# A hybrid block on one core: the softmax in two parts of queries, and one written order behind the linear attention

## The chip, the core and the metric

The kernel runs on one core of one Trainium2 chip. The metric is device time in microseconds (us), as the median of the runs. The engines are TensorE (PE: matmul, with its weight loads as PEld), VectorE (DVE), ScalarE (ACT), GpSimd (POOL) and SyncE (SP, which issues the transfers). Each engine takes its own instructions in order; between engines there are only semaphores, which one instruction raises and another waits for.

## The reference, cut to what matters

Everything is float32. x has T = 1024 tokens of D = 256. Four residual steps follow one another:

```
x = x + linear_attention(layernorm(x))   # 16 heads of 128, 4 key/value heads, rotary, decay, wo
x = x + moe(layernorm(x))                # 8 experts, top 2, gelu; every expert is computed, gates weigh them
x = x + softmax_attention(layernorm(x))  # 16 heads of 16, rotary, causal, q/k/v biases, wo
x = x + moe(layernorm(x))                # the same weights again
```

The linear attention passes a state (128 x 128 per head) from each chunk of tokens to the next. The MoE takes 8 logits, keeps the two largest with softmax shares, and sums gate x gelu(x W_e + b_e) over the experts, followed by an output projection. The softmax attention is causal over all 1024 tokens.

## The kernel before

**Tiles.** Tokens are worked in NC = 8 chunks of 128 rows. PSUM has 8 banks of 128 x 512 floats; `two_banks` are pairs of them. Products that need full precision are split in a high and a low part, three products each (`project_parts`, L877 to L883).

**The loop over the chunks** (`step1`, on every engine, called by `pipeline`). In one step the norm of chunk s, the linear attention of chunk s-1 and the first MoE of chunk s-2 run together, their instructions interleaved by hand on every engine. Chunk 0's linear attention thus stands without experts, chunks 1 to 7 stand with the experts of chunks 0 to 6, and the MoE of chunk 7 (`LAST`) is done behind the loop. On TensorE an expert product (`expert`, L989) stands behind the attention product (`attend`, L955) and ahead of the state product (`state_sums`, L946), whose bank VectorE's state update (`advance`, L1324) sets free.

**The preparation of the softmax** (`step2`): chunk by chunk the norm (VectorE), its transposes, the q, k and v projections, biases, the rotation (products on VectorE and GpSimd), a stack of high and low parts (`q_stack`, `k_stack`), four groups of transposes (`turn_stack`, L1073), and the copies to `qT_all` and `kT_all` (`keep`), half of them on ScalarE (L769), half on VectorE (L1470).

**The softmax** (`softmax_order`, L276). The heads are worked in NG = 4 groups of 4, and inside a group in two halves of 512 queries. Each group has 20 score pieces of which only the row maxima are read (`score_max`, `read_max`); the maxima are transposed (`turn_maxima`) and sent by small transfers into spare rows of `qT_all`, so that the second scoring (`score_exp`, 20 pieces) comes out with the maximum subtracted. Then ScalarE takes the exponential (`exponentials`, L815, four buffers `exps`), GpSimd clears what lies in the future (`clear_future`), TensorE forms the weighted sums (`weigh`, 12 a group, in bank 7), and these are copied, transposed and divided (`divide`). The maxima run ahead of the exponentials by `LEAD` pieces. Score pieces take the bank pairs 0, 1, 2 in turn; bank 6 holds the transposes.

**The last stage** (`step4`): per chunk the output projection of the softmax, the residual, and the second MoE, in a pipeline of four steps. Its first two steps are put into the last group of the softmax (`AHEAD`), the others follow when all groups are done.

Of the kernel before, what the change touches and what calls it, by code (L numbers as in the profile page):

```python
# [5 lines left out]
P = 128  # L6
# [25 lines left out]
HALF = T // W  # L32


class Norm:


    def __init__(self, name, sb, sem, split):
# [3 lines left out]
        self.rstd = sb(f"{name}_rstd", [P, 1], F32)  # L42
        self.xn = sb(f"{name}_xn", [P, D], F32)
# [13 lines left out]
def hybrid_block(nc, x, wqT, wkvT, woT, router_w, expert_w, out_w, qkvbT, wobT, qkv_b, expert_b, out_b, wob_b,  # L57
# [14 lines left out]
    with ctx:  # L72
# [16 lines left out]
        halves_f = sb("halves_f", [P, 2, 2, P], F32)  # L89
# [11 lines left out]
        gelus = sb("gelus", [P, E, D], F32)  # L101
# [17 lines left out]

        wq_high = early("wq_high", [P, KD, H * DH], F32R)  # L120
# [35 lines left out]
        v_tok = sb("v_tok", [P, NC, D], F32)  # L156
        v_group = sb("v_group", [P, 2, NC, GB, 32], F32)
        max_part = sb("max_part", [P, GB, HALF * NC], F32)
        max_all = sb("max_all", [P, 2, 2, NC], F32)
        max_halves = sb("max_halves", [P, 4, 2, HALVES, NC], F32R)  # L160
        maxT = sb("maxT", [P, P], F32)
        middle = ExitStack()

        def mid(name, shape, dt):
            return middle.enter_context(nc.sbuf_tensor(name, shape, dt))

        qk_lin = mid("qk_lin", [P, 2, HB, DB], F32)
        qk_cos = mid("qk_cos", [P, 2, HB, DB], F32)
        qk_sin = mid("qk_sin", [P, 2, HB, DB], F32)
        qk_rot = mid("qk_rot", [P, 2, HB, DB], F32)  # L170
        q_stack = mid("q_stack", [P, HB, STACK, DB], F32R)
        k_stack = mid("k_stack", [P, HB, STACK, DB], F32R)
        middle.close()
        exps = sb("exps", [P, EXPS, 2, W], F32)
        o_rows = sb("o_rows", [P, 2, W], F32)
        o_den = sb("o_den", [P, HALF, W // P, GB], F32)
        o_tok = sb("o_tok", [P, NC, HB, DB], F32)
        o_now = sb("o_now", [P, D], F32)
# [32 lines left out]
        stackT_done, stackT_read_act, stackT_read_dve = (  # L211
            sem("stackT_done"), sem("stackT_read_act"), sem("stackT_read_dve"))
        max_scored, max_read, max_step, max_staged, max_turned, maxT_ready, aux_ready = (
            sem("max_scored"), sem("max_read"), sem("max_step"), sem("max_staged"), sem("max_turned"),
            sem("maxT_ready"), [[sem(f"aux_ready_{g}_{p}") for p in range(2)] for g in range(NG)])
# [3 lines left out]
        values_moved, den_ready = sem("values_moved"), sem("den_ready")  # L219
        o_read, o_turned, o_ready = sem("o_read"), sem("o_turned"), sem("o_ready")  # L220
        tok_ready = sem("tok_ready")
# [10 lines left out]
              for g in range(HKV)],  # L232
# [7 lines left out]
            (mask_loaded, [(halves_f[rows, i], src.rearrange("(a p) k -> p a k", a=2))  # L240
                           for i, src in enumerate((identity, mask_qk)) for rows in (slice(0, P // 2), slice(P // 2, P))]),
# [6 lines left out]
        all_loaded = {signal: 16 * len(group) for signal, group in loads + [(soft_loaded, late_loads)]}  # L248
# [6 lines left out]
        max_pieces = [(p, tiles) for p in range(2) for tiles in (  # L255
            [[(0, 0), (4, 1)], [(1, 0), (5, 1)]] + [[(t, 0)] for t in range(2, NC)] + [[(6, 1)], [(7, 1)]])]

        exp_pieces = [(f, kb, pairs) for f in range(HALF) for kb in range((f + 1) * W // P) for pairs in (
            [[0, 1]] if (f + 1) * W - kb * P <= W // 2 else [[0], [1]])]
        quads = [(f, kb) for f in range(HALF) for kb in range((f + 1) * W // P)]  # L260
        NM, NE, NQ = len(max_pieces), len(exp_pieces), len(quads)
        LEAD = NM + 4
        TURN_LAG, WEIGH_LAG, OUT_LAG = 2, 2, 2
        AHEAD = (14, 18)

        def max_span(t, f):

            n = min(W, (t + 1) * P - f * W)
            return f * W, n, f * W + n == (t + 1) * P
# [6 lines left out]
        def softmax_order():  # L276

            slots, due = [], []

            def later(at, *slot):  # L280
                due.append((at, slot))
# [1429 lines left out]
```

## Time and profile before

| | us |
|---|---|
| median of 3 runs (638.8 to 642.03) | 639.07 |
| profiled execution: time | 638.96 |
| profiled execution: span, first to last instruction | 637.5 |
| TensorE busy | 561.3 (88%) |
| VectorE busy | 395.5 (62%) |
| ScalarE busy | 260.2 (41%) |
| GpSimd busy | 226.9 (36%) |
| mean granted clock of TensorE, share of 2.4 GHz | 0.943 |

Busy times are of the whole span; they are averages over stages with different limits. By stage of the span: the loop until about 327 us, the preparation of the softmax until about 404, the softmax until about 561, the last stage until the end. TensorE's granted clock has two levels, 1.2 and 2.4 GHz; a stage's figure is the mean share of 2.4.

### The profile page before, as it was taken

What the parts mean: (1) busy time and instruction counts of PE and PEld (TensorE: products, weight loads), DVE (VectorE), ACT (ScalarE), POOL (GpSimd) and SP (SyncE); (2) the same over time, 40 slices, a digit from 0 to 9 for tenths busy, and PEclk for the clock granted to TensorE, in tenths of its full rate; (3) what the DMA queues carried; (4) which work ended last, traced back from release to release, by engine and by line L of the source; (5) the groups of instructions that cost most, each with busy time, mean ns of one, the idle gap of its engine ahead of it and who ended that gap; (6) DMA issues with size and microseconds to landing.
All of it is one profiled execution on the core that took longest, in us unless ns stands there. A gap on an engine that the chain in (4) does not pass through costs nothing.

```text
span 637.5 us, 9733 instructions
## 1 busy us (share of the span) xinstructions
PE 561.3 (88%) x3056; PEld 378.8 (59%) x3056; DVE 395.5 (62%) x843; ACT 260.2 (41%) x489; POOL 226.9 (36%) x364
## 2 busy tenths in 40 slices
PE   4799999999999999999977876888898978689995
PEld 3467676776867768677755544544343423368883
DVE  4756556465564655656346787797787840168885
ACT  4545434244242342431412333115565667334542
POOL 2607236072260631616315445002121221346652
PEclk9999999999999999999989799557999998799998
DMA  8920000000000000000300000000000000000000
GB/s 274 389 110 1 1 1 2 1 0 0 0 0 0 0 0 0 0 0 0 117 1 1 0 1 1 1 3 2 2 3 2 2 3 1 1 1 17 8 17 25
DMA packets 8126, 15.69 MB, mean 25 GB/s; under 512 B 1568, under 2 KB 5280, under 8 KB 7584
## 3 DMA queue, kind: packets, MB, share of 16 engines
q1 hardware_dynamic: 8096, 15.31, 6.8%
q8 instruction: 17, 0.28, 0.2%
q14 instruction: 13, 0.11, 0.1%
HBM read 14.12 MB, written 1.05 MB: 24 GB/s over the span
## 4 chain that ended last, share of the span: by engine, by line
PE 66%; DVE 11%; ACT 6%; POOL 6%; issue 6%; DMA 2%; SPq 2%; DVEq 0%; POOLq 0%; ACTq 0%
PE banks L974 9%; PE banks L880 7%; PE banks L882 7%; PE banks L881 7%; PE banks L1187 5%; ACT exps L823 5%; PE banks L961 5%; PE banks L944 4%; PE banks L874 4%; PE banks L963 4%; PE banks L952 4%; DVE max_part L1552 3%; PE banks L1168 3%; PE banks L1144 2%; PE banks L936 2%
## 5 line engine op out<-in xcount | busy, mean ns | idle before, releaser
L1552 DVE TENSOR_REDUCE max_part<-banks 128x2 f32<-128x768 f32 (+2 forms) x80 | 87.3, 1116 | 19.1 <-PE banks L1154 14.0
L823 ACT ACTIVATE exps<-banks 128x1024 f32<-128x1024 f32 (+1 forms) x80 | 71.7, 939 | 44.8 <-PE banks L1168 44.6
L702 ACT ACTIVATE gelus<-biased 128x512 f32<-128x512 f32 x64 | 40.1, 629 | 87.1 <-DVE biased L1368 86.4
L595 POOL TENSOR_SCALAR_AFFINE_SELECT exps<-exps 128x256 f32<-128x256 f32 (+1 forms) x48 | 23.4, 495 | 132.3 <-ACT exps L823 132.3
L1368 DVE TENSOR_TENSOR biased<-banks,expert_bias 128x512 f32<-128x512 f32 x64 | 44.4, 729 | 26.4 <-PE banks L882 24.7
L974 PE MATMUL banks<-wo_sb,oT 128*128 128x256 f32 x256 | 59.0, 379 | 0.0
L1144 PE MATMUL banks<-kT_all,qT_all 64*128 64x384 f32 (+3 forms) x192 | 43.3, 476 | 15.0 <-ACT exps L823 11.1
L464 POOL TENSOR_SCALAR moe_var<-moe_mv 128x1 f32<-128x1 f32 x16 | 4.4, 276 | 145.2 <-DVE moe_mv L1264 145.2
L880 PE MATMUL banks<-expert_high,moe_xnT 128*128 128x512 f32 x128 | 55.1, 430 | 0.4 <-DVE biased L1368 0.4
L974 PEld LDWEIGHTS banks<-wo_sb,oT 128*128 128x128 f32 x256 | 47.6, 190 | 9.7 <-issue 3.8
L481 POOL TENSOR_TENSOR q_rot<-rot_c,rot_s 128x512 f32<-128x512 f32 x32 | 42.4, 1326 | 29.9 <-DVE rot_c L1278 28.9
L882 PE MATMUL banks<-expert_high,moe_xnT_low 128*128 128x512 f32 x128 | 50.6, 395 | 0.0
L881 PE MATMUL banks<-expert_low,moe_xnT 128*128 128x512 f32 x128 | 50.4, 394 | 0.0
L1331 DVE SCALAR_TENSOR_TENSOR state<-state,banks 128x128 f32<-128x128 f32 x112 | 24.7, 282 | 36.7 <-PE banks L963 34.4
L1187 PE MATMUL banks<-exps,v_group 128*32 128x512 f32 (+3 forms) x384 | 43.0, 523 | 2.2 <-POOL exps L595 1.5
L1379 DVE SCALAR_TENSOR_TENSOR mixed<-gelus,gates,mixed 128x256 f32<-128x256 f32 x96 | 41.9, 485 | 2.1 <-ACT mixed L711 1.9
L690 ACT COPY oT<-banks 128x512 f32<-128x512 f32 x32 | 18.8, 587 | 58.0 <-PE banks L963 53.6
L1168 PE MATMUL banks<-qT_all,kT_all 64*128 64x512 f32 (+3 forms) x192 | 38.1, 434 | 3.4 <-DMA qT_all<-maxT 2.8
L1321 DVE TENSOR_TENSOR prob<-banks,intra_sb 128x512 f32<-128x512 f32 x32 | 22.1, 692 | 28.9 <-PE banks L944 28.9
L1277 DVE TENSOR_TENSOR rot_s<-banks,sina_sb 128x512 f32<-128x512 f32 x40 | 27.5, 689 | 17.8 <-PE banks L882 17.6
L1144 PEld LDWEIGHTS banks<-kT_all,qT_all 64*128 64x128 f32 x192 | 21.2, 228 | 28.9 <-ACT exps L823 18.4
L963 PEld LDWEIGHTS banks<-qT,state 128*128 128x128 f32 x224 | 29.4, 192 | 13.4 <-issue 13.4
(158 smaller groups left out, 1194.9 us busy)
## 6 DMA issues: line engine op xcount, KB each, us to landing
wq_raw<-in_wqT SPq DMA_DIRECT2D x4, 512.0 KB, 7.7
expert_raw<-in_expert_w SPq DMA_DIRECT2D x1, 2048.0 KB, 13.5
wo_sb<-in_woT SPq DMA_DIRECT2D x1, 2048.0 KB, 13.7
wkv_raw<-in_wkvT SPq DMA_DIRECT2D x2, 512.0 KB, 5.0
intra_sb<-in_intra SPq DMA_DIRECT2D x1, 1024.0 KB, 8.9
expert_bias<-in_expert_b SPq DMA_DIRECT2D x1, 1024.0 KB, 14.1
out<-xs SPq DMA_DIRECT2D x8, 128.0 KB, 1.7
xs<-in_x SPq DMA_DIRECT2D x1, 896.0 KB, 10.8
```

What stands on the lines that cost most here:

```text
L481: pool.tensor_tensor(q_rot[:, b, :], rot_c[:, slot, :], rot_s[:, slot, :], ALU.add).then_inc(q_added, 1)
L823: act.activation(exps[:, e % EXPS, :, 0:n * len(pairs)], two_banks[homes["exp", g, i][0]][:, :, 0:n * len(pairs)], ACT.Exp).then_inc(exp_d ...
L880: pe.matmul(ps, L.xnT[:, k, :], high[:, k, :], start=(k == 0), stop=False)
L881: pe.matmul(ps, L.xnT[:, k, :], low[:, k, :], start=False, stop=False)
L882: last = pe.matmul(ps, L.xnT_low[:, k, :], high[:, k, :], start=False, stop=(k == KD - 1))
L963: last = pe.matmul(ps[:, h * P:(h + 1) * P], state[:, g * GR + h, :], qT[:, g % 2, h * P:(h + 1) * P], start=False, stop=(h == GR - 1))
L974: last = pe.matmul(bank[LIN["y"]][:, 0:D], oT[:, h, :], wo_sb[:, h, :], start=(h == 0), stop=(h == H - 1))
L1144: last = pe.matmul(ps[:, h, at:at + n], qT_all[rows, pair, t * P:(t + 1) * P], kT_all[rows, pair, k0:k0 + n], start=(at == 0), stop=not di ...
L1168: last = pe.matmul(ps[:, h, c * n:(c + 1) * n], kT_all[rows, pair, kb * P:(kb + 1) * P], qT_all[rows, pair, q0:q0 + n], start=True, stop=True)
L1187: last = pe.matmul(bank[7][32 * h:32 * h + 32, q0 - f * W:q0 - f * W + n], v_group[:, g % 2, kb, h, :], exps[:, (NE * g + i) % EXPS, h % 2 ...
L1368: dve.tensor_tensor(biased[:, j % 2, :], bank[banks[j]][:], expert_bias[:, j * W:(j + 1) * W], ALU.add).then_inc(expert_read, 1)
L1552: dve.tensor_reduce(dst, src, AX.X, ALU.max).then_inc(max_read, 1)
```

## The change

1. **The loop.** `linear_chunks` takes the place of `pipeline`: with EARLY = 4, the linear attention of chunks 1 to 3 runs without experts, that of chunks 4 to 7 with the experts of chunks 0 to 3. Inside the loop `mix_two` and the sums of experts 2 and 3 come earlier, and `gelus` has half its buffers, so the third and fourth gelu of a chunk wait for sums of the first two.
2. **Behind the loop** there is one list of 1138 slots (`order_text`). Every engine walks it in that order and takes the slots that are its own; `@n` is the PSUM bank, and a slot that takes a bank waits until what stood there before has been read. The list holds the MoE of chunks 4 to 7, the softmax preparation of all chunks, the softmax, the output projections and the second MoE.
3. **The softmax** has the half of the queries as its outer loop: all four groups for queries 0 to 511, then all four for 512 to 1023. The maxima of a pair of heads go out per half (16 units, 64 transfers in place of 32 of twice the size); two short pieces are read by two reductions.
4. **What moves between engines:** behind the loop the normalising goes from VectorE to ScalarE (`scale_and_shift`), for which GpSimd makes a shift (`deviation`); all `keep` copies are ScalarE's.
5. **What falls away:** GpSimd's moves of the values into groups (`move_values`) and its copies of the outputs (`o_now`): `v_all` holds 16 values and a one for each head and is used as it is.
6. **Loads:** the masks' four transfers are issued when the linear attention of all chunks is done.

The diff, cut to its core (`gelu` and `wait` have unchanged lines around the marks):

```diff
+EARLY = 4
+VALUE = DB + 1
+TILES = W // P
...
-        gelus = sb("gelus", [P, E, D], F32)
+        gelus = sb("gelus", [P, E // 2, D], F32)
...
+        mask_loads = [(halves_f[rows, i], src.rearrange("(a p) k -> p a k", a=2))
+                      for i, src in enumerate((identity, mask_qk)) for rows in (slice(0, P // 2), slice(P // 2, P))]
...
+        def unit_tiles(f):
+            if f == 0:
+                return [[(0, 0), (1, 0)], [(2, 0)], [(3, 0)]]
+            return [[(t, 0)] for t in range(TILES, NC)] + [[(4, 1), (5, 1)], [(6, 1)], [(7, 1)]]
+        max_pieces = [(u, tiles) for u in range(HALF * PAIRS) for tiles in unit_tiles(u // PAIRS)]
+        exp_pieces = [(f, g, kb, pairs) for f in range(HALF) for g in range(NG) for kb in range((f + 1) * TILES)
+                      for pairs in ([[0, 1]] if (f + 1) * W - kb * P <= W // 2 else [[0], [1]])]
+        quads = [(f, g, kb) for f in range(HALF) for g in range(NG) for kb in range((f + 1) * TILES)]
...
+            stats4 casts0 base4 moments4 stats5 rsqrt4 soft_stats0 soft_moments0 soft_stats1 pads0 normalize4
+            moments5 turn_norm4@0 stats6 copy_norm4 low_norm4 route4@0 expert16@1 logits4 choose4 locate4 name4
+            rsqrt5 soft_rsqrt0 normalize5 expert17@2 bias16 shares4 moments6 gelu16 stats7 soft_normalize0
+            soft_moments1 soft_stats2 expert18@3 bias17 gelu17 soft_turn0@4 rsqrt6 bias18 mix_two4 expert19@5
...
+            read_max5 score_max7@2 soft_normalize6 soft_turn6@6 stage1 score_exp0@0 soft_copy6 low11 exponent0
...
+            clear76 rsqrt10 gelu32 score_exp77@2 score_exp78@4 expert33@6 exponent77 expert34@1 bias33 exponent78
...
+            expert40@1 exponent79 stats11 soft_base4 bias39 moments11 route10@0 mix_two9 clear79 expert41@6 logits10
...
+            mix_two15 base15 gelu62 mix61 mix62 gelu63 mix63 turn_mixed15@5 copy_mixed15 project15@5 residual15
...
+        def read_order():
+            slots, homes, held = [], {}, {}
+            for token in order_text.split():
+                name, _, at = token.partition("@")
+                kind = name.rstrip("0123456789")
+                slot = kind, int(name[len(kind):])
+                slots.append(slot)
+                if at:
+                    before = []
+                    for b in range(int(at), int(at) + (2 if kind in PAIR_OF_BANKS else 1)):
+                        if b in held and held[b] not in before:
+                            before.append(held[b])
+                        held[b] = slot
+                    homes[slot] = int(at), before
...
+        PAIR_OF_BANKS = ("score_max", "score_exp")
+        NARROW = ("turn_norm", "route", "turn_mixed", "project", "soft_turn", "v", "turn_out", "out")
+        slots, homes = read_order()
+        max_order = [n for kind, n in slots if kind == "score_max"]
+        def home(*slot):
+            first = homes[slot][0]
+            if slot[0] in PAIR_OF_BANKS:
+                return two_banks[first // 2]
+            return bank[first][:, 0:D] if slot[0] in NARROW else bank[first]
...
+        def linear_chunks(eng, step):
+            step(0, None, None)
+            step(1, 0, None)
+            if EARLY < NC - 1:
+                with eng.Fori(2, NC - EARLY + 1) as i:
+                    step(i, i - 1, None)
+            for k in range(EARLY):
+                lin = NC - EARLY + k
+                step(lin + 1 if lin < NC - 1 else None, lin, k)
...
+            sp.wait_ge(lin_res, NC)
+            for dst, src in mask_loads:
+                sp.dma_start(dst, src).then_inc(mask_loaded, 16)
...
+            def place_maxima(u):
+                f, pair = divmod(u, PAIRS)
+                sp.wait_ge(maxT_ready, u + 1)
+                for h in range(2):
+                    for half in range(HALVES):
+                        row = h * P // 2 + AUX + half
+                        src = 32 * (u % 2) + (h * HALVES + half) * TILES
+                        sp.dma_start(qT_all[row:row + 1, pair, f * W:(f + 1) * W].bitcast(F32),
+                                     maxT[src:src + TILES, :]).then_inc(aux_ready[u], 16)
...
+            def deviation(n, L):
+                alone(pool, L.s_mv, n + 1)
+                pool.tensor_scalar(L.var[:], L.mv[:, 1:2], EPS, None, ALU.add).then_inc(L.s_var, 1)
+                pool.wait_ge(L.s_var, n + 1)
+                wait(pool, L.s_xn, n)
+                pool.tensor_tensor(L.rstd[:], L.var[:], minus_half[:], ALU.pow).then_inc(L.s_rstd, 1)
+                pool.wait_ge(L.s_rstd, n + 1)
+                pool.tensor_scalar(L.shift[:], L.mv[:, 0:1], L.rstd[:], -1.0, ALU.mult, ALU.mult).then_inc(L.s_shift, 1)
...
             def gelu(n, j):
                 act.wait_ge(expert_read, 4 * n + j + 1)
-                if j:
-                    wait(act, mix_step, MIX * n - (MIX - 2 * j))
-                act.activation(gelus[:, 2 * j:2 * j + 2, :].rearrange("p e d -> p (e d)"), biased[:, j % 2, :],
+                if j < 2:
+                    wait(act, mix_step, MIX * (n - 1) + 4 + 2 * j)
+                elif j == 2:
+                    act.wait_ge(mix_first, 2 * (n + 1))
+                else:
+                    act.wait_ge(mix_step, MIX * n + 2)
+                pair = 2 * (j % 2)
+                act.activation(gelus[:, pair:pair + 2, :].rearrange("p e d -> p (e d)"), biased[:, j % 2, :],
                                ACT.Gelu_apprx_tanh).then_inc(gelu_done, 1)
...
+            def keep(n, k):
+                act.wait_ge(stackT_done, 4 * n + k + 1)
+                pairs = slice(k % 2 * PAIRS // 2, (k % 2 + 1) * PAIRS // 2)
+                act.copy((kT_all if k // 2 else qT_all)[:, pairs, chunk_cols(n)],
+                         home("stack", 4 * n + k)[:].rearrange("p (h t) -> p h t", t=P)).then_inc(stack_read, 1)
...
+            def scale_and_shift(n, c, L, first):
+                act.wait_ge(L.s_shift, n - first + 1)
+                wait(act, L.s_xT, n)
+                act.activation(L.xn[:], xs[:, c, :], ACT.Identity, scale=L.rstd[:], bias=L.shift[:]).then_inc(L.s_xn, 1)
...
+            def take_home(kind, n):
+                for slot in homes[kind, n][1]:
+                    pe.wait_ge(*released(slot))
+                return home(kind, n)
```

## Rows read from the trace of the kernel before

**Rows 1.** Stages: start:end length, busy PE PEld DVE ACT POOL (xcount), PEclk, DMA, GB/s.
```profile
46.12:288.91 242.79, 239.22 (x1106) 176.21 (x1105) 136.31 (x342) 90.55 (x211) 92.82 (x126) 1.00 0.00 0
327.10:403.65 76.55, 55.37 (x246) 38.39 (x247) 54.38 (x111) 24.92 (x48) 34.71 (x50) 0.85 0.00 1
403.65:437.14 33.49, 27.63 (x174) 15.00 (x174) 30.18 (x34) 5.36 (x7) 2.16 (x5) 0.50 0.01 1
446.41:477.59 31.18, 26.89 (x270) 12.50 (x267) 24.53 (x31) 19.05 (x24) 6.41 (x13) 1.00 0.01 2
518.57:561.37 42.80, 30.94 (x219) 12.73 (x215) 5.22 (x17) 24.99 (x32) 10.80 (x22) 0.88 0.01 1
561.37:627.14 65.77, 65.55 (x329) 54.05 (x330) 55.85 (x168) 29.89 (x66) 39.88 (x89) 1.00 0.04 13
577.88:586.53 8.65, 8.65 (x46) 7.22 (x45) 7.76 (x25) 4.05 (x10) 5.52 (x12) 1.00 0.05 17
361.69:368.40 6.71, 5.24 (x30) 3.60 (x29) 5.59 (x13) 2.84 (x6) 3.30 (x4) 1.00 0.00 0
```

**Rows 2.** TensorE timeline, loop: start us, us, instruction, count [idle before].
```profile
248.41 0.58 PE L880 MATMUL banks<-wkv_high,lin_xnT 128*128 128x512 f32 x1
...
288.91 0.58 PE L880 MATMUL banks<-wkv_high,lin_xnT 128*128 128x512 f32 x1
```

**Rows 3.** TensorE timeline in one period of the last stage.
```profile
584.99 1.03 PE L874 MATMUL banks<-wob_sb,oT_b 128*128 128x256 f32 x4
585.86 1.03 PE L874 MATMUL banks<-out_w_sb,mixedT 128*128 128x256 f32 x4
586.53 0.36 PE L880 MATMUL banks<-router_high,moe_xnT 128*128 128x8 f32 x1
```

**Rows 4.** TensorE timeline in chunk 0, without experts.
```profile
23.94 0.63 PE L936 MATMUL banks<-ident,q_rot 128*128 128x128 f32 x4 [0.33 <-POOL q_rot L484]
...
26.71 1.13 PE L944 MATMUL banks<-qT,kT 128*128 128x512 f32 x2 [0.19 <-DVE state L1331]
...
31.72 1.12 PE L952 MATMUL banks<-v_dec,k_rot 128*128 128x512 f32 x2 [1.20 <-DVE state L1331]
...
36.72 1.12 PE L952 MATMUL banks<-v_dec,k_rot 128*128 128x512 f32 x2 [1.04 <-DVE state L1331]
```

**Rows 5.** TensorE timeline at the end.
```profile
627.14 1.02 PE L874 MATMUL banks<-out_w_sb,mixedT 128*128 128x256 f32 x4
...
631.71 0.44 PE L1004 MATMUL banks<-ident,mixed 128*128 128x128 f32 x2 [3.55 <-DVE mixed L1383]
```

**Rows 6.** TensorE timeline, softmax preparation of one chunk.
```profile
361.69 0.38 PE L869 MATMUL banks<-ident,soft_xn 128*128 128x128 f32 x2
361.91 1.04 PE L1081 MATMUL banks<-ident,q_stack 128*128 128x128 f32 x8
...
363.65 2.75 PE L874 MATMUL banks<-qkvb_sb,soft_xnT 128*128 128x512 f32 x8
```

**Rows 7.** Groups by line and shape: xcount | busy us, mean ns | idle.
```profile
L711 ACT ACTIVATE mixed<-gelus,gates 128x256 f32<-128x256 f32 x32 | 14.4, 497 | 0.3 <-POOL gates L516 0.3
...
L1473 DVE CAST qT_all<-banks 128x512 f32 x4 | 2.8, 692 | 0.3
...
L702 ACT ACT_TABLE_LOAD x2 | 2.6, 1283 | 0.0
...
L464 POOL TENSOR_SCALAR moe_var<-moe_mv 128x1 f32<-128x1 f32 x16 | 4.4, 276 | 145.2 <-DVE moe_mv L1264 145.2
```

**Rows 8.** TensorE timeline, first instructions behind the loop.
```profile
330.67 0.66 PE L869 MATMUL banks<-ident,soft_xn 128*128 128x128 f32 x2 [3.57 <-DVE soft_xn L1269]
...
331.88 4.88 PE L874 MATMUL banks<-qkvb_sb,soft_xnT 128*128 128x512 f32 x8
```

**Rows 9.** The sync engine's queue timeline, the late loads.
```profile
310.34 0.44 SPq L444 DMA_DIRECT2D wob_bias<-in_wob_b  x1
```

**Rows 10.** DMA issues by line: size, median us to landing.
```profile
ident<-in_identity SPq DMA_DIRECT2D x1, 64.0 KB, 2.0
```

More of the change, by code:

```diff
@@ L621, in _, with soft_base_of @@
[L621 to L632 removed]
+            def soft_base_of(c):
+                pool.wait_ge(moe_res, c + 1)
+                wait(pool, soft_res, c)
+                pool.tensor_tensor(xw[:], xs[:, c, :], wob_bias[:], ALU.add).then_inc(soft_base, 1)
@@ L742, in step1 @@
                 if moe is not None:
+                    mix_two(moe)
                     gelu(moe, 2)
@@ L852, in _ @@
-            for kind, g, i in softmax_slots:
-                if kind == "exp":
-                    exponentials(g, i)
-                elif kind == "sums":
-                    read_sums(g, i)
-                elif kind == "turn":
-                    read_maxima(g, i)
-                elif kind == "ahead":
-                    step4(*chunks_at(i, 4))
-            pipeline(act, step4, 4, first=len(AHEAD))
+                    copy_mixed(moe, bank[5][:, 0:D])
+            linear_chunks(act, step1)
@@ L1230, in _, with turn_sums @@
-            pe.wait_ge(stackT_read_act, 2 * NC)
-            pe.wait_ge(stackT_read_dve, 2 * NC)
-            for kind, g, i in softmax_slots:
-                if kind == "exp":
-                    score_exp(g, i)
+            def turn_sums(k):
+                pe.wait_ge(o_read, k + 1)
+                ps = take_home("outs", k)
+                for t in range(TILES):
+                    last = pe.transpose(ps[:, t * P:(t + 1) * P], o_rows[:, t * P:(t + 1) * P], ident[:])
+                last.then_inc(o_turned, 1)
@@ new lines, in turn_out, with project_out @@
+            def turn_out(c):
+                ps = take_home("turn_out", c)
+                pe.wait_ge(o_ready, NG * (c // TILES + 1))
+                for k in range(KD):
+                    last = pe.transpose(ps[:, k * P:(k + 1) * P],
+                                        o_tok[:, c, k * HB // KD:(k + 1) * HB // KD, :].rearrange("p h e -> p (h e)"), ident[:])
+                last.then_inc(obT_done, 1)
+            def project_out(c):
+                ps = take_home("out", c)
+                pe.wait_ge(obT_ready, c + 1)
+                project(ps, oT_b, wob_sb).then_inc(soft_out, 1)
@@ L1253, in _ @@
-            pe.wait_ge(o_ready, HALF * NG)
-            pipeline(pe, step4, 4, first=len(AHEAD))
+                    turn_sums(n)
+                elif kind == "turn_max":
+                    turn_maxima(n)
+                elif kind == "turn_out":
+                    turn_out(n)
+                elif kind == "out":
+                    project_out(n)
         @block.vector
@@ L1619, in _, with soft_stats @@
-            for kind, g, i in softmax_slots:
-                if kind == "max":
-                    read_max(g, i)
-                elif kind == "stage":
-                    stage_max(g, i)
-                elif kind == "outs":
-                    divide(g, i)
-                elif kind == "ahead":
-                    step4(*chunks_at(i, 4))
-            dve.wait_ge(o_ready, HALF * NG)
-            pipeline(dve, step4, 4, first=len(AHEAD))
+            def soft_stats(n):
+                dve.wait_ge(moe_res, n + 1)
+                wait(dve, LB.s_mv, n)
+                stats(n, n, LB)
```

1024 lines of the change are left out of this document (487 added, 537 removed).

## The prediction

> **What bounds the kernel now.** I read the busy time of the engines by stage first, then TensorE's own timeline inside each stage, then the groups of instructions for single prices. The stages [rows 1] are to be read by the gap between their length (first number) and TensorE's busy time. In the loop over the chunks TensorE is busy 239.2 of 242.8 us: there is nothing to fill, and one chunk takes 288.91 - 248.41 = 40.5 us [rows 2]. The last stage, the second MoE, is as full: 65.55 of 65.77. Between the two lies the slack: 55.4 of 76.6 us while the softmax queries and keys are made, 27.6 of 33.5 where only maxima are scored, 26.9 of 31.2 in one of the steady softmax groups, 30.9 of 42.8 behind them. No other engine is full there either (VectorE 54.4, 30.2, 24.5 and 5.2 us of the same stretches), so these stretches are bound by hand-overs between engines, in a fixed order. The clock column says that the slack is paid twice: granted clock 0.85, 0.50 and 0.88, that is up to a whole stretch at 1.2 instead of 2.4 GHz, in the stages where TensorE pauses, and 1.00 in the full ones.
>
> **The change, part by part.**
>
> *Three chunks of the loop lose their experts.* Before, chunk n of linear attention carries the experts of chunk n-1; after, chunks 1 to 3 carry none, chunks 4 to 7 carry those of 0 to 3, and 4 to 7 come behind. On TensorE one chunk of experts is the period of the last stage, 8.65 [rows 1], without its output projection, 585.86 - 584.99 = 0.87 [rows 3], so 7.78 us. But a chunk without experts has been run already, chunk 0, and it shows what they covered: waits of 0.33, 0.19, 1.20 and 1.04 us [rows 4], mostly for VectorE's state update, which starts only when the attention product just ahead of it has ended; an expert product stood in between. That is 2.76 us. So each of the three chunks saves 7.78 - 2.76 = 5.0, and TensorE leaves the loop at 327.1 - 15.1 = 312.0 us. The earlier mix_two and mix (2, 4) in the loop, and the halved gelus, cost nothing there: ScalarE is busy 90.6 and VectorE 136.3 of 242.8 us [rows 1]. Without that cover the six scaled sums would sit on the path, as they do once at the very end (3.55 us, [rows 5]).
>
> *The work behind the loop.* TensorE's products are nearly the same in number; what changes is where they stand. At full clock: 12 chunks of experts x 7.78 = 93.4; 8 output projections x 0.87 = 7.0; 8 chunks of softmax preparation, each transposes 363.65 - 361.69 = 1.96 plus projections 2.75 [rows 6], 8 x 4.71 = 37.7; the softmax, whose 80 + 80 score pieces and 48 weighted sums are cut by halves of queries but have the same columns, 4 groups x 26.89 = 107.6 [rows 1]; 16 transposes of maxima instead of 8, at no more than the 0.22 us of 361.69 to 361.91 [rows 6], 1.8. Sum 247.5 us.
>
> Would another engine be fuller? VectorE: 12 experts x (7.76 - 0.40 for the normalising that goes to ScalarE) = 88, 8 x (5.59 - 2 x 0.69 - 0.41) = 30 since both its PSUM copies of a chunk [rows 7] go to ScalarE, 4 x 24.53 = 98, some 5 for maxima read in two pieces: 222 [rows 1, 7]. ScalarE: 12 x (4.05 + 0.50) = 55, 8 x (2.84 + 1.2 + 0.5) = 36, 4 x 19.05 = 76: 167, with the 0.50 us of a scaled 128x256 activation [rows 7] as the price of one normalising. GpSimd: 12 x 5.52, 8 x 3.3 and 4 x 6.41 make 118, plus 20 small shifts at 0.28 each [rows 7], less the copies (values per group, outputs per chunk) that fall away. So TensorE bounds the stretch, VectorE is second with 25 us of room, and what moves between the others lies under them. If VectorE's cover fails, the most that its moves give back is their sum: 16 x 0.69 + 20 x 0.4 = 19 us.
>
> *The start of the written order.* TensorE waits for all eight chunks, then for the norm of chunk 4. Before, that gap was 3.57 us [rows 8]. Now ScalarE, which does the norm, first casts the masks, and their four loads are issued only when the linear attention is done: 4 x 0.44 on the queue, 2.0 to land [rows 9, 10], and two casts at no more than the 0.50 of a 128x256 activation [rows 7], so 4.8 us; the normalising's own 0.5 is about what the last linear residual is ahead of TensorE's end. So 4.8, then 1.2 from the first transpose to the first product, and the half clock after the pause, 4.88 instead of 2.75 us for one set of projections [rows 6, 8]: 2.1. Together 8.1.
>
> *The end* stays: 637.5 - 627.14 = 10.4 us from the last projection but one [rows 5], of which the 0.67 of 585.86 to 586.53 [rows 3] is in the sum above: 9.7.
>
> *The other edits.* Maxima go out in 64 transfers of half the size instead of 32; the sync queue issues one in about 0.44 us [rows 9], 28 us over a stretch of 150, with nothing but the stores behind it. Several waits per instruction instead of one, and code without loops: the softmax was already unrolled, so nothing.
>
> *Function tables.* ScalarE now meets exponentials and gelus in turn near the end of the softmax: six switches behind the loop instead of two. One load is 1.28 us [rows 7], so 5.1 us more, beside some 100 us in which ScalarE is idle: nothing in the sum, 5 us if all of it lay on the path. The Trainium skill speaks against such an order ("ScalarE: Activation LUTs", section "Table sets: the hidden batching unit": do all calls of one set before switching) and prices a switch higher, about 2.66 us with its drain (section "What ACT_TABLE_LOAD costs"); the load row agrees with its 1283 ns, the drain no row here shows. By that price the worst case would be about 11 us, not 5.
>
> *Stalls* are the one term with no row of its own. Two rows bound it: in the steady softmax group TensorE idles 4.3 of 31.2 us, 13.8%, in the last stage 0.3% [rows 1]. The new order puts the full kind of work (experts, projections) between the waits of the other, but in one fixed sequence per engine, with one normalised chunk and one set of exponentials' buffers as before. I take the middle, 7%: 247.5 / 0.93 = 266.1, so 18.6 us.
>
> **Sum.** 312.0 + 8.1 + 247.5 + 18.6 + 9.7 = 595.9 us of span; the profiled execution's time is 1.5 over its span (638.96 against 637.5), so 597. Its 638.96 is the median of the runs shown, 639.07, within 0.02%. With stalls of 0.3% it is 580, with 13.8% 619.
>
> **The rivals.**
> 1. *The written order stalls like the old softmax.* For it: the three pairs of PSUM banks and four buffers of exponentials are unchanged, and a late read of a maximum holds every later product on TensorE, experts too. Against: the 4.3 us of a group [rows 1] are shared out among 40 pieces, and what is put between them, a projection or a fourth of a chunk's experts, is longer than such a wait. 606 to 619.
> 2. *It fills nearly everything,* as the loop does: 580 to 588.
> 3. *Half clock.* In the stretch that only scores maxima the clock was 0.50 for 33 us though TensorE was busy 27.6 of them [rows 1]. The new order has runs of five to ten maxima in a row. If the scoring of one half of the queries, half of 107.6, ran at 1.2 GHz throughout, 54 us more of TensorE time, less the stalls that it would swallow (about 19): 632.
> 4. *The moved experts come on top: slower.* If the stretch behind keeps its length because the chain score, exponential, weighted sum sets it, three more chunks of experts there cost 3 x 7.78 = 23.3 and the loop gives only 15.1: 638.96 + 8.2 = 647. It decides from the point where the new order recovers less than 8.2 us of the idle time. Against: 21 + 6 + 4 x 4.3 + 12 = 56 us of idle TensorE lie there, and the softmax preparation (no experts within before, but for one chunk) has work of four chunks to take in.
> 5. *Table switches* on the path: 5 us more, 602. For it: the load row, and that the switches stand where the experts of chunk 8 and the last exponentials are waited for by turns. Against: ScalarE's room.
>
> **How the numbers follow.** Forecast, 588 to 606: 0.53, and rival 5, whose 602 lies in that range: 0.05. Rival 1: 0.22. Rival 2: 0.10. Rival 3 and other losses between 619 and 636: 0.03. Within 0.5%, which is about what a measurement of this kernel can tell from no change: 0.02. Rival 4 or worse: 0.05. Faster by over 0.5% is 0.53 + 0.05 + 0.22 + 0.10 + 0.03 = 0.93. The range from 580 to 619 takes in the first four with 0.90; its ends are the two bounds of the stall, and I see nothing that narrows it.
>
> **What would show it.** Loop: chunks without experts of some 35.5 us, with stalls before the state products, and the others still 40.5. First product behind the loop about 6 us after the last of the loop, at half clock. Behind it TensorE busy above 90%, VectorE around 80%, granted clock at 1.00 nearly everywhere, where it was 0.50 to 0.88. ScalarE with four more table loads and no engine waiting for them. The last stage shorter than 65.8 us, since four of its eight chunks are begun under the softmax. The prediction is wrong if TensorE idles over 14% behind the loop, if VectorE is the fuller engine there, or if the clock is at half in the softmax.

## The result, and the profile after

The changed kernel takes 618.16 us (median of 4 runs, 616.70 to 624.06), the kernel before on the same chip 638.93 (636.32 to 642.03): a ratio of 0.969, 95% interval 0.9612 to 0.9769. So the change gains 3.1%; the forecast, 597 us, was a gain of 6.6%, and the range (580 to 619) held the time only at its edge. Part of the forecast came true (the idle time, the gap behind the loop and the end), but the gain is 21 us short, and three terms of the sum account for it.

The page of the changed kernel's profiled execution: busy times, then TensorE's busy tenths and granted clock in 40 slices.

```profile
span 622.3 us, 9462 instructions
...
PE 562.3 (90%) x3064; PEld 373.7 (60%) x3064; DVE 381.6 (61%) x839; ACT 287.1 (46%) x537; POOL 228.5 (37%) x370
...
PE   4889898998999999999959999888899899999995
...
PEclk9999999999999999999989999999858899999997
```

Two places stand out: one slice at 5 where the loop ends (as before), and a dip of the clock in slices 28 to 31, about 435 to 495 us, in the middle of the new order.

Which of the sum's terms are these? First the loop, on TensorE's timeline (start, us, instruction, count, idle before it). A chunk without experts begins at 83.38 and ends at 120.13:

```profile
83.38 0.58 PE L961 MATMUL banks<-wkv_high,lin_xnT 128*128 128x512 f32 x1
...
91.90 0.66 PE L1017 MATMUL banks<-ident,q_rot 128*128 128x128 f32 x4 [0.73 <-POOL q_rot L584]
...
103.99 1.13 PE L1033 MATMUL banks<-v_dec,k_rot 128*128 128x512 f32 x2 [1.04 <-DVE state L1390]
...
109.84 1.13 PE L1033 MATMUL banks<-v_dec,k_rot 128*128 128x512 f32 x2 [1.04 <-DVE state L1390]
...
120.13 0.58 PE L961 MATMUL banks<-wkv_high,lin_xnT 128*128 128x512 f32 x1
```

It lasts 36.75 us where 35.5 was forecast. The waits for the state are close to those of [rows 4]; the wait for the rotated queries, 0.33 us there, is 0.73. With experts a chunk still takes 40.4 us, as in [rows 2]. The windows of one chunk without experts and one with them (columns as in [rows 1]):

```profile
83.38:120.13 36.75, 33.34 (x149) 23.04 (x147) 14.34 (x35) 11.03 (x27) 11.36 (x11) 1.00 0.00 0
197.30:237.70 40.40, 39.77 (x187) 29.33 (x185) 22.52 (x57) 14.87 (x35) 15.44 (x21) 1.00 0.00 1
```

The start of the written order, all engines in order of time (the rows that answer to [rows 8]):

```profile
318.49 0.26 POOL L692 TENSOR_SCALAR moe_shift<-moe_mv,moe_rstd 128x1 f32<-128x1 f32 x1
...
320.16 0.40 ACT L853 CAST ident_bf<-halves_f 128x256 bf16<-128x256 f32 x1 [6.08 <-DMA halves_f<-in_mask_qk]
320.47 0.40 ACT L854 CAST mask_bf<-halves_f 128x256 bf16<-128x256 f32 x1
320.78 0.59 ACT L913 ACTIVATE moe_xn<-xs,moe_shift,moe_rstd 128x256 f32<-128x256 f32 x1
...
321.52 0.66 PE L950 MATMUL banks<-ident,moe_xn 128*128 128x128 f32 x2 [5.25 <-ACT moe_xn L913]
...
323.24 0.35 PE L961 MATMUL banks<-router_high,moe_xnT 128*128 128x8 f32 x1 [1.07 <-DVE moe_xnT_low L1357]
```

The norm's shift is ready at 318.75; ScalarE stands before the masks until 320.16. That is the gap that the prediction worked out (4.8; measured 5.25).

Behind it, in stretches of 15 us (columns as in [rows 1]):

```profile
390.00:405.00 15.00, 12.83 (x100) 7.08 (x100) 13.39 (x27) 9.07 (x15) 5.34 (x10) 1.00 0.01 3
405.00:420.00 15.00, 13.60 (x133) 8.21 (x133) 14.77 (x24) 8.97 (x15) 5.92 (x8) 1.00 0.01 2
420.00:435.00 15.00, 12.03 (x106) 6.24 (x104) 11.72 (x19) 6.38 (x11) 1.79 (x4) 0.96 0.01 2
435.00:450.00 15.00, 13.03 (x108) 6.27 (x106) 13.21 (x17) 5.45 (x9) 2.81 (x6) 0.81 0.01 2
450.00:465.00 15.00, 14.16 (x90) 6.22 (x90) 10.18 (x19) 6.17 (x9) 2.54 (x5) 0.53 0.00 1
```

TensorE (first busy column) has gaps here, VectorE (third) is full at 405 to 420, and from 434 on the clock is down. What TensorE waited for in the whole span (us in total, times, longest):

```profile
PE banks L1233 <- DMA qT_all<-maxT: 4.2, 6, 2.0
PE banks L1233 <- DVE max_part L1571: 3.6, 8, 0.8
...
PE banks L1209 <- DVE max_part L1571: 0.5, 2, 0.3
```

The longest of them, on the timeline of all engines:

```profile
427.30 4.88 SPq L545 DMA_DIRECT2D qT_all<-maxT  x8
...
430.80 0.51 PE L1233 MATMUL banks<-qT_all,kT_all 64*128 64x512 f32 x2 [0.59 <-DMA qT_all<-maxT]
...
433.27 0.50 PE L1233 MATMUL banks<-qT_all,kT_all 64*128 64x512 f32 x2 [1.96 <-DMA qT_all<-maxT]
```

The maxima of two pairs of heads are ready together, their eight issues take 4.88 us of the sync queue (0.61 each), and TensorE stands for 0.59 and 1.96 us before the first scores that need them. At 433.9 the clock falls to half. The kernel before had shown the price of such an issue already, in a row of its sync queue that the prediction did not read (four issues, 2.90 us):

```profile
416.87 2.90 SPq L452 DMA_DIRECT2D qT_all<-maxT  x4
```

The end is as before: 4.25 us before the last transposes, against 3.55 of [rows 5].

### The profile page after: what moved, and what is told of

It reads as the page before. It is cut to its first block, busy times and chain, and to the rows that moved or that the text cites. A ratio compares the mean times of both kernels' runs of the same rounds, so it can differ in the third digit from the quotient of the medians.

```text
span 622.3 us, 9462 instructions
## 1 busy us (share of the span) xinstructions
PE 562.3 (90%) x3064; PEld 373.7 (60%) x3064; DVE 381.6 (61%) x839; ACT 287.1 (46%) x537; POOL 228.5 (37%) x370
## 4 chain that ended last, share of the span: by engine, by line
PE 66%; DVE 13%; issue 7%; POOL 5%; SPq 3%; ACT 3%; DMA 3%; DVEq 0%; POOLq 0%; ACTq 0%
PE banks L1055 9%; PE banks L961 7%; PE banks L963 7%; PE banks L962 7%; DVE max_part L1571 5%; PE banks L1042 5%; PE banks L1025 5%; PE banks L1253 4%; PE banks L1044 4%; PE banks L1033 4%; PE banks L955 3%; PE banks L1233 3%; PE banks L1209 3%; PE banks L1017 2%; POOL q_rot L581 2%
## 5 line engine op out<-in xcount | busy, mean ns | idle before, releaser
L1571 DVE TENSOR_REDUCE max_part<-banks 128x2 f32<-128x256 f32 (+2 forms) x96 | 86.3, 951 | 18.9 <-PE banks L1209 12.0
L1427 DVE TENSOR_TENSOR biased<-banks,expert_bias 128x512 f32<-128x512 f32 x64 | 43.0, 686 | 23.5 <-PE banks L963 21.7
L1438 DVE SCALAR_TENSOR_TENSOR mixed<-gelus,gates,mixed 128x256 f32<-128x256 f32 x96 | 49.1, 563 | 5.6 <-ACT gelus L788 4.7
L1253 PE MATMUL banks<-exps,v_all 128*32 128x512 f32 (+3 forms) x384 | 44.9, 552 | 1.0 <-POOL exps L676 0.4
L1233 PEld LDWEIGHTS banks<-qT_all,kT_all 64*128 64x128 f32 x192 | 17.8, 205 | 38.7 <-issue 12.4
L1209 PE MATMUL banks<-kT_all,qT_all 64*128 64x128 f32 (+2 forms) x192 | 38.1, 443 | 1.3 <-DVE max_part L1571 0.5
L1033 PE MATMUL banks<-v_dec,k_rot 128*128 128x512 f32 x56 | 29.4, 607 | 8.5 <-DVE state L1390 8.5
```

The source lines that it names most:

```text
L1033: pe.matmul(ps[:], k_rot[:, g * DH:(g + 1) * DH], v_dec[:, g % 2, :], start=True, stop=True).then_inc(state_added, 1)
L1209: last = pe.matmul(ps[:, h, at:at + n], qT_all[rows, pair, t * P:(t + 1) * P], kT_all[rows, pair, k0:k0 + n], start=(at == 0), stop=not di ...
L1233: last = pe.matmul(ps[:, h, c * n:(c + 1) * n], kT_all[rows, pair, kb * P:(kb + 1) * P], qT_all[rows, pair, q0:q0 + n], start=True, stop=True)
L1253: last = pe.matmul(bank[7][32 * h:32 * h + 32, q0 - f * W:q0 - f * W + n], v_all[:, kb, v0:v0 + 32], exps[:, i % EXPS, h % 2, c * n:(c + 1 ...
L1571: last = dve.tensor_reduce(max_part[:, u, :, k, t % TILES], scores[:, :, at:at + n], AX.X, ALU.max)
```

## The experiments

Times are medians; the clock differs among executions of one kernel, and the changed kernel's profiled one (624.06, mean clock 0.964) is its longest (the others 0.974 to 0.982). So the kernel was run again on the same chip as two of the experiments (two transfers, both), and the account is made on that execution (618.65 us, span 616.9). The other experiments were on other chips, on which the kernel before took 639.1 to 639.2 us instead of 638.05, so a difference of a microsecond between runs of two chips says nothing.

**The changed kernel again.** 

> The changed kernel as it is, on the same chip as the three kernels below, so that differences of a few microseconds can be read. Expected 618 us with single executions from 616 to 624, the spread following the granted clock.

Measured: 618.85 us (617.43 to 619.44), ratio 0.9687 (0.9655 to 0.9718). Its windows, everything behind the loop and the scoring stretch:

```profile
321.21:607.08 285.87, 265.65 (x1778) 164.34 (x1778) 218.37 (x459) 171.79 (x284) 111.76 (x224) 0.96 0.01 4
390.00:450.00 60.00, 52.50 (x443) 28.24 (x445) 54.01 (x86) 29.86 (x49) 15.87 (x26) 0.93 0.01 2
```

**Two transfers instead of four for the maxima.** The count that the scores wait for is halved with them.

```diff
-for half in range(HALVES):
-    row, src = h * P // 2 + AUX + half, 32 * (u % 2) + (h * HALVES + half) * TILES
-    sp.dma_start(qT_all[row:row + 1, ...], maxT[src:src + TILES, :])
+row, src = h * P // 2 + AUX, 32 * (u % 2) + h * HALVES * TILES
+sp.dma_start(qT_all[row:row + HALVES, ...], maxT[src:src + HALVES * TILES, :])
```

> The changed kernel with the maxima of a pair of heads sent by two transfers of twice the size instead of four, so 32 issues on the sync queue instead of 64; nothing else differs. In the changed kernel eight issues in a row took 4.88 us of that queue from 427.30 on, and TensorE waited 0.59 and 1.96 us for their landing; the clock fell to half at 433.9, right behind. Theory A, the queue's issues are on the path: the waits for the maxima's transfers fall from 4.2 us to under 2, the pause of 1.96 us shrinks to under 0.5, and with it the half clock right behind; 3 to 8 us less than the changed kernel, 610 to 615 us. Rival B, the waits are the transfer's own time to land and what comes ahead of it (maxima, transpose, copy): under 1 us less, 617 to 618 us, and the clock falls at the same place.

Measured: 612.25 us (610.59 to 613.28), ratio 0.9586 (0.9555 to 0.9617), 6.6 us less than the changed kernel beside it. All engines at the same place, then two windows:

```profile
427.15 2.55 SPq L544 DMA_DIRECT2D qT_all<-maxT  x4
...
430.86 0.50 PE L1232 MATMUL banks<-qT_all,kT_all 64*128 64x512 f32 x2 [0.32 <-DMA qT_all<-maxT]
```

```profile
420.00:435.00 15.00, 14.11 (x121) 6.95 (x121) 14.18 (x23) 7.90 (x14) 2.53 (x5) 1.00 0.01 2
435.00:450.00 15.00, 13.15 (x120) 6.50 (x118) 13.76 (x21) 6.48 (x10) 3.33 (x7) 0.89 0.01 2
```

Theory A: the queue is held half as long, the two waits are down to one of 0.32, and the half clock behind them is gone; what is left of it in this execution, beside the start, are two falls of 3.4 us, at 441 and 482. Of the 6.6 us some 2 are waits (TensorE's idle time behind the loop falls from 20.2 to 18.3), and 5.0 are clock (half of its busy time at half clock falls from 11.3 to 6.3).

**Two waits taken on by order.**

```diff
-stats4 casts0 base4 ...  copy_norm4 low_norm4
+stats4 base4 ...         copy_norm4 casts0 low_norm4
 # TensorE, chunks 1 to 3 (no experts)
+lin_project(lin, 0, 1)
 state_sums(lin, 3)
 scores(lin, 3)
-lin_project(lin, 0, 2)
+lin_project(lin, 1, 2)
 attend(lin, 3)
```

> Two waits of the changed kernel are taken on by order alone. At the start of the written order the casts of the masks stand behind the copy of the first norm on ScalarE, not ahead of its normalising: the pause of 5.25 us should become 3.2. In the chunks of the loop that have no experts (chunks 1 to 3) a quarter of the output projection (1.7 us) stands ahead of the last state product, which waits 1.04 us for VectorE: that wait should go in three chunks, 3.1 us. Theory A, both terms are real stalls of the path: 5.1 us less than the changed kernel, 613 us in its fast executions 610, and a chunk without experts of 35.7 us. Rival B, the waits only move on (to the attention product behind, which then waits for the masked scores, and to the router's logits): 617 to 618 us, chunk 36.7 us.

Measured: 612.85 us (612.14 to 613.88), ratio 0.9586 (0.9524 to 0.9647), 5.3 us under the 618.16: theory A. The loop's last product ends at 311.9 instead of 316.3, and the gap behind it is 3.28 instead of 5.25. The clock still fell at 426, 443 and 481: the transfers were left as they were.

**Both.** 

> The two order edits (masks' casts behind the first norm's copy; a quarter of the output projection ahead of the last state product in chunks without experts) and the two transfers instead of four together. If the terms add: the 5.3 us that the two waits gave, and whatever the transfers give, 605 to 611 us. If the two transfers give nothing: 612 to 613 us.

Measured: 604.98 us (604.03 to 608.22), ratio 0.9491 (0.9455 to 0.9527): faster than both kernels, and the two gains add up or better (618.85 - 6.6 - 5.3 = 607). Windows, TensorE's timeline (one chunk without experts, then the start) and its waits:

```profile
315.55:593.06 277.51, 259.15 (x1778) 161.96 (x1778) 217.57 (x460) 172.02 (x287) 113.80 (x226) 0.99 0.02 5
390.00:450.00 60.00, 53.81 (x505) 28.57 (x506) 57.84 (x91) 31.78 (x51) 16.47 (x30) 1.00 0.01 3
```

```profile
82.03 0.58 PE L960 MATMUL banks<-wkv_high,lin_xnT 128*128 128x512 f32 x1
...
117.47 0.59 PE L960 MATMUL banks<-wkv_high,lin_xnT 128*128 128x512 f32 x1
...
315.55 0.66 PE L949 MATMUL banks<-ident,moe_xn 128*128 128x128 f32 x2 [3.27 <-ACT moe_xn L912]
```

```profile
PE banks L1235 <- DVE max_part L1573: 3.6, 8, 0.8
...
PE banks L1211 <- DVE max_part L1573: 1.2, 4, 0.5
...
PE banks L1235 <- DMA qT_all<-maxT: 0.4, 1, 0.4
```

The chunk is at 35.44 us, the forecast's 35.5. In this execution the clock never falls between the start and the end (mean 0.990; two of the six, at 608 us, have 0.980), although TensorE is hardly busier in the scoring stretch (53.8 of 60 us; before 52.5, of which part ran at half clock).

**More work for TensorE in the scoring stretch.**

```diff
 ps = take_home("score_max", j)
+if 24 <= j < 67:
+    pe.matmul(ps[:, 0, :], qT_all[:, pair, 0:P], kT_all[:, pair, 0:W], start=True, stop=True)
```

> The changed kernel took 618.2 us (616.7 to 624.1). Here each of the 43 score pieces 24 to 66 whose maxima are read gets one more 128-row, 512-column product ahead of it, into the bank that it is about to overwrite; nothing else differs, and the result is the same. Added TensorE work: 43 x 0.22 us at full clock = 9.3 us. Theory A, the pauses of TensorE between the scoring pieces bring the granted clock down: the 31 us at half clock between 434 and 495 us of the profiled execution shrink to under 7, which gives back up to 12 us, and about half of the added products fall into the 7 to 8 us of pauses; 610 to 617 us. Rival B, the clock is down for another reason, or the extra products simply add: half clock as before, 623 to 629 us.

Measured: 629.37 to 640.78 us in ten executions, ratio 0.9917 (0.9866 to 0.9969, from the six up to 638.75): theory A is out, and rival B's 623 to 629 is exceeded as well. Its fastest execution, with a mean clock of 0.983, is 12.7 us longer than the changed kernel's fastest with 0.982 (616.70): at an equal clock nothing of the added work (9.3 us by the estimate) was hidden in the pauses. In its profiled execution (640.44, one of the longest) TensorE waits 1.71 us for the same transfer, the clock falls at 433.3, and it stays at half for 37.5 us, with TensorE busy nearly throughout:

```profile
435.00:465.00 30.00, 29.11 (x126) 13.12 (x122) 14.88 (x18) 6.14 (x10) 2.92 (x6) 0.50 0.00 1
```

So more work between the pauses does not keep the clock up while the pause itself stands (mean clock 0.959 to 0.983, the changed kernel's 0.964 to 0.982); with the pause cut (two transfers) the fall right behind it was gone. The 37.5 us are of a long execution and do not explain why the fastest one is slower. Why the clock stayed down so long is open.

**Maxima over half of the columns.** `scores[:, :, at:at + n // 2]` in `read_max`, first in the changed kernel, then in the one with all three edits.

> Leaves out part of the computation: each maximum is taken over the first half of its columns only, so VectorE reads half as much in its 96 reductions (86 us in the changed kernel, about 55 expected here); all else is as in the changed kernel. Theory A, VectorE's reductions are what TensorE waits for between 390 and 495 us (VectorE busy 97 to 98 of 100 in part of it), and these waits bring the clock down: the waits for maxima, direct or through their transfer (together 8.1 us), go to under 3, the half clock there goes too, 603 to 611 us. Rival B, the waits are the latency of the hand-overs (transpose, copy, transfer), which a shorter read does not change: 614 to 618 us, clock as before.

Measured: 613.80 us (611.92 to 618.41), ratio 0.9617 (0.9541 to 0.9693), at the lower edge of B, and the half clock stays. The waits for maxima themselves go, but those for the transfers grow from 4.2 to 6.7 us: the pieces end sooner, and the queue is then what is late.

> The kernel with all three edits (605.0 us); leaves out part of the computation: each maximum is taken over the first half of its columns only, so VectorE has some 32 us less to do between 370 and 515 us, where it is busy up to 14.8 of 15. Theory A, VectorE is what holds the scoring stretch now: TensorE's waits for maxima (3.6 + 1.2 us) go, and the order gains 6 to 10 us: 595 to 599 us. Rival B, TensorE's own work sets the length there, and VectorE's fullness is just under it: at most the 4.8 us of these waits, likely 2 to 4, 601 to 603 us.

Measured: 597.48 us (597.02 to 597.79), ratio 0.9344 (0.93 to 0.9389), 7.5 us less than with all three edits, measured on another chip (by the two ratios, 9): theory A. Its windows, the reductions and what TensorE still waits for of them:

```profile
315.59:585.84 270.25, 254.74 (x1778) 160.91 (x1778) 181.98 (x460) 171.84 (x286) 114.36 (x226) 0.99 0.02 5
390.00:450.00 60.00, 55.19 (x540) 29.26 (x538) 41.66 (x98) 35.68 (x55) 16.60 (x29) 1.00 0.01 3
```

```profile
L1573 DVE TENSOR_REDUCE max_part<-banks 128x2 f32<-128x128 f32 (+2 forms) x96 | 49.8, 554 | 28.8 <-PE banks L1211 16.3 <-PE banks L1221 11.8 <-issue 0.2
```

```profile
PE banks L1235 <- DVE max_part L1573: 0.5, 1, 0.5
```

With VectorE relieved, TensorE's idle time falls by 2.9 us (18.4 to 15.5) and its busy time, for the same 1778 products, by 4.4; in both executions the half clock is that of the start alone, so the 4.4 are not clock. The likely reading is that part of what the profile counts as TensorE's work was waiting for VectorE in pieces too short to show; no row shows these pieces themselves.

**Another way to relieve VectorE:** the subtractions `low` of the softmax stacks on GpSimd (`dve.` becomes `pool.` in `low`).

> The kernel with all three edits (605.0 us) with the 16 subtractions that make the low parts of softmax queries and keys moved from VectorE to GpSimd, which is busy 2.6 to 6.7 of 15 us where VectorE is busy 13.3 to 14.8. VectorE loses some 7 us of work between 340 and 425 us, GpSimd gains 10 to 12. Theory A, VectorE is the bound of that stretch: 2 to 5 us less, 600 to 603 us. Rival B, the subtraction lies on the chain rotation, high part, low part, transpose, and gets longer: 605 to 609 us.

Measured: 606.77 us (605.98 to 608.79), ratio 0.9501 (0.9454 to 0.9548), within the interval of the kernel with all three edits: no gain, rival B's time. It takes work from VectorE before the stretch where it is full (42.7 to 37.0 us between 340 and 390, but 57.8 to 57.4 between 390 and 450), and TensorE once waits 1.9 us for GpSimd's subtraction.

**The experts of chunks 4 to 6 back in the loop.** `EARLY = 7`, and their slots taken out of `order_text`; first in the changed kernel, then in the one with all three edits.

> Undoes one part of the change: the experts of chunks 0 to 6 run in the loop again (one chunk behind the linear attention), and the slots of chunks 4 to 6 are taken out of the written order; the rest of that order is the same. Measured so far: a loop chunk with experts lasts 40.5 us, one without 36.75, so the loop gets 3 x 3.75 = 11.3 us longer. Theory A, the stretch behind the loop is filled to the brim with TensorE work, so that experts there cost their full 7.78 us: it gets 23.3 us shorter and the kernel takes about 606 us, faster than the changed kernel. Rival B, the experts behind the loop fill pauses that are there anyway: the stretch keeps most of its length, 620 to 629 us. A value between, 610 to 618, would say that about half of each expert chunk is hidden behind the loop.

Measured: 619.67 us (615.50 to 620.47), ratio 0.967 (0.96 to 0.974), no difference from the changed kernel. The loop is 10.7 us longer, and the stretch behind shorter by 285.87 - 276.95 = 8.9, though 23.3 us of experts are gone from it (the 13.7 of the next expectation is against the longest execution of the changed kernel); its clock is lower (0.92 against 0.96):

```profile
331.93:608.88 276.95, 252.00 (x1664) 148.80 (x1664) 194.35 (x398) 158.79 (x257) 98.22 (x190) 0.92 0.02 5
```

> The kernel with all three edits (605.0 us), but with the experts of chunks 0 to 6 in the loop again: the slots of chunks 4 to 6 taken out of the written order, the masks' casts behind the first softmax norm's copy. The loop is then 3 x (40.5 - 35.7) = 14.4 us longer. Theory A, with the waits behind the loop mended TensorE is so full there that the experts cost their full 7.78 us: 23.3 us less behind the loop, 594 to 600 us. Rival B, what is left behind the loop without them is bound by other hand-overs, as in the first run of this kind (13.7 us less): 604 to 607 us. Over 607 us would say that moving the experts pays by itself once the chunks without them stall less.

One more edit goes with it: GpSimd waits for the load of the output bias before its first sum with it.

Measured: 610.03 us (608.31 to 612.26), ratio 0.9548 (0.951 to 0.9586), 5.0 us slower than with the experts behind the loop (3.6 by the two ratios, as the chips differ; all six executions lie above all six of that kernel). The loop is 14.6 us longer (its end at 326.8 against 312.3), the stretch behind 277.51 - 266.13 = 11.4 shorter:

```profile
331.35:597.48 266.13, 242.41 (x1664) 145.63 (x1664) 193.44 (x398) 159.00 (x259) 98.09 (x190) 0.97 0.02 5
```

So experts behind the loop lengthen that stretch by half or less of their TensorE time, 8.9 and 11.4 of 23.3 us. The windows say why. Without them TensorE's products, counted at full clock, are 22.8 us shorter in both pairs, close to the 23.3 priced; but TensorE idles 4.8 and 5.4 us longer (20.2 to 25.0, 18.4 to 23.7), and the half clock takes 9.1 and 6.0 us more (11.3 to 20.4, 2.5 to 8.5). So with the experts there TensorE pauses less and is less at half clock, as the prediction argued. In the change as it was made they are worth nothing all the same, since each chunk of the loop that they leave gets only 3.65 us shorter; mended, 4 to 5 us. The 19 to 20 us that the change gained come from the rest of it: the new order, and the moves and omissions of points 2 to 6 of the change. No run takes these apart.

## Why the prediction was wrong, by its own steps

The sum of 595.9 us against the account of the second execution of the changed kernel, span 616.9:

| term | forecast | measured | |
|---|---|---|---|
| loop's end on TensorE | 312.0 | 316.0 | +4.0 |
| gap at the start | 4.8 | 5.2 | +0.4 |
| idle behind it (1.2 + 18.6) | 19.8 | 285.87 - 265.65 = 20.2 | +0.4 |
| half clock, TensorE time lost | 2.1 | 11.3 | +9.2 |
| TensorE's products at full clock | 247.5 | 265.65 - 11.3 = 254.4 | +6.9 |
| end | 9.7 | 9.8 | +0.1 |

**The clock, the step that failed first.** "Granted clock at 1.00 nearly everywhere" and 2.1 us for it were wrong: half of TensorE's busy time at half clock is 11.3 us here (about 18 in the longest execution), 3.0 of it at the start, where 2.1 were forecast, and 8.2 in the scoring, where nothing was. The larger part of that goes back to the step headed "the other edits", which put the 64 transfers at nothing. The queue's total of 28 us, on which it rested, was not the point, and the price of an issue was taken from a load of another tensor (0.44, [rows 9]) where the kernel before had 0.73 for this very transfer. What counts is that two units come due together and eight issues stand between a maximum and the scores that need it. Two issues per unit gave 6.6 us, 5.0 of them clock. The other 3.3 us in the scoring are two falls that were left, gone in the profile of the kernel with all three edits; their cause is open. Rival 3 foresaw the half clock, at a chance of 0.03, but in another form: not the whole scoring of one half (54 us), but the stretch behind a pause.

**TensorE's products, +6.9.** The sum took its prices from stages in which one kind of work ran by itself, and made VectorE second "with 25 us of room" over the whole stretch. VectorE's total was right (222; measured 218.4), its place was not: 54.0 of 60 us between 390 and 450, 57.8 when the transfers are mended. Halving its reductions took 4.4 us off TensorE's busy time and 2.9 off its idle time. The prediction's condition "if VectorE is the fuller engine there" holds for that stretch, not for the whole (265.7 for TensorE). That halving was run on the kernel with all three edits; how much of the 6.9 of the changed kernel is VectorE's was not separated.

**The loop, +4.0.** Three chunks at 36.75 instead of 35.5. The cover that the experts gave, priced from chunk 0 at 2.76 us, was right: TensorE idles 36.75 - 33.34 = 3.4 us in a chunk without experts and 40.40 - 39.77 = 0.6 in one with them, a difference of 2.8. What was mis-sized is the experts' own time, 7.78 us, taken from the last stage: in the loop TensorE's busy time falls by 39.77 - 33.34 = 6.4 only, so a chunk gives back 3.65 us instead of 5.0, and three of them 4.1 less. Behind the loop the same experts did cost 22.8 / 3 = 7.6; why the loop gives back less was not tried. With a quarter of the output projection ahead of the last state product the chunk is at 35.4, so another order made good what the price had missed.

**Right:** the gap at the start, down to its cause (casts behind the norm's copy: 5.2 to 3.3 us); the end; the sum of TensorE's idle time, 7.1% where 7% was taken; and the function tables. The 7% was the middle between two bounds, with no row of its own, so that hit is luck. ScalarE loads eight tables, four more than before; from 540 to 555 us, with three of them, TensorE is busy throughout.

```profile
540.00:555.00 15.00, 15.00 (x88) 10.64 (x87) 7.76 (x20) 11.42 (x16) 5.80 (x15) 1.00 0.00 0
```

The Trainium skill's rule is to batch activation calls by table set ("ScalarE: Activation LUTs", section "Table sets: the hidden batching unit"), which this order does not do. Here it cost TensorE nothing that the trace shows, as ScalarE has idle time beside the loads (busy 11.4 of 15 us). No run was made without the switches.

**The rivals.** Rival 1 (606 to 619) names the time that came, but not its mechanism: 13.8% of idle time was its ground, and there is 7.1%. Rival 4 has a true core: behind the loop the experts cost part of their time, and the loop gave back less than assumed, so that moving them broke even.

## What to carry to other kernels

A small transfer that stands between a result and its use is priced by the issues queued ahead of it when it comes due, not by the queue's average load; take the price from that transfer's own row. Read "which engine is fuller" in stretches of some 15 us where the kind of work changes, as a total hides the stretch in which the second engine is full. And when work is moved out of a full loop, take both what it covered and what it costs from that loop itself; a few lines of order can be worth as much as the move (5.3 us against 4 to 5 here).

## What the runs showed of the hardware

All six profiled executions with four transfers per unit have a wait of TensorE of 1.71 to 1.97 us for them in the scoring stretch, and in each the granted clock falls from 2.4 to 1.2 GHz for the first time in that stretch within 1.2 us of the end of that wait. In the five with two transfers the wait is 0.3 to 0.5 us, and the clock stays at 1.00 there. The Trainium skill describes waits for a transfer that bring the clock down again and again ("TensorE: Matmul & The Clock Gate", section "HAM oscillation — how this bites in real kernels"); the waits in its example are longer than those measured here. But a pause of that size is not the only way down. In the kernel with two transfers the clock fell at 440.8 behind three short waits:

```profile
438.49 0.50 PE L1232 MATMUL banks<-qT_all,kT_all 64*128 64x256 f32 x4 [0.20 <-DVE max_part L1570]
439.35 0.44 PE L1232 MATMUL banks<-qT_all,kT_all 64*128 64x128 f32 x4 [0.36 <-DVE max_part L1570]
440.20 0.50 PE L1232 MATMUL banks<-qT_all,kT_all 64*128 64x512 f32 x2 [0.41 <-ACT exps L893]
```

The kernel with all three edits has the same three waits, of 0.20, 0.36 and 0.41 us, at 432 to 434, and its clock did not fall. So the order of waits alone does not settle whether it falls. The executions of one kernel differ by some microseconds along with their mean clock (the changed kernel's from 616.70 us at 0.982 to 624.06 at 0.964).

Unexpected is the way back, too. The changed kernel was at half clock for 3.4 to 20.5 us at a time. In the longest of these, in its first profiled execution, TensorE was busy without a gap for 18 us before the clock rose:

```profile
453.20:471.20 18.00, 18.00 (x104) 7.83 (x98) 10.83 (x17) 7.24 (x10) 2.11 (x4) 0.50 0.01 2
```

The Trainium skill says that activity releases the clock ("TensorE: Matmul & The Clock Gate", section "What's actually happening"); in this trace 18 us of a TensorE that the profile shows as busy passed first. What decides it was not tried.
